# First layer of a two-layer network: the output projection of two attention branches with its weights stationary, summed transposed and turned to rows once a branch

**Trace summary.** The page is one execution under the profiler, slowest core; times in us unless marked ns, Lnnn a source line. Parts: engine busy times, 40 slices in busy tenths (PEclk is TensorE's granted clock), DMA queues, the critical chain, the costliest instruction groups (busy, mean ns, idle before and its releaser), DMA issues. The chain is left out here.

```text
span 559.5 us, 10540 instructions; the slowest of 8 cores (550.9 to 559.5 us)
## 1 busy us (share of the span) xinstructions
PE 512.4 (92%) x3500; PEld 452.5 (81%) x3500; DVE 396.6 (71%) x1009; ACT 334.2 (60%) x810; POOL 294.6 (53%) x335
## 2 busy tenths in 40 slices
PE   3868999999999899997999999999999996899995
PEld 3657879889888698896888888999999995476774
DVE  5876686676876676887777552799999895385452
ACT  2766775664895695885676443667766752045453
POOL 2256496253595575675655110777866762224441
PEclk9998999999999899997999999999999999799998
DMA  7670100300201402000002310899778720000000
GB/s 197 139 191 20 39 1 2 95 1 14 81 2 54 155 1 95 2 2 0 2 2 55 134 39 1 305 285 311 245 240 263 245 67 0 1 0 2 1 1 17
DMA packets 24601, 46.25 MB, mean 83 GB/s; under 512 B 3666, under 2 KB 17388, under 8 KB 24548
## 3 DMA queue, kind: packets, MB, share of 16 engines
q1 hardware_dynamic: 24548, 45.58, 26.7%
HBM read 45.35 MB, written 0.22 MB: 81 GB/s over the span
## 5 line engine op out<-in xcount | busy, mean ns | idle before, releaser
L812 ACT ACTIVATE l_pr<-l_pr,l_nm 120x964 f32<-120x964 f32 (+4 forms) x56 | 56.0, 999 | 27.8 <-DVE l_nm L986 27.4
L2060 POOL TENSOR_TENSOR e_gl<-e_gf,e_gh 128x212 fp32r<-128x212 f32 x56 | 49.9, 894 | 40.1 <-ACT e_gh L1933 40.0
L986 DVE CUSTOM_DVE_ANT_0 l_pr<-g_banks,g_mask 120x964 f32<-120x964 f32 (+3 forms) x48 | 55.2, 1151 | 19.3 <-PE g_banks L67 19.3
L65 PE MATMUL l_psO<-l_pth,l_vh 128*128 128x240 f32 (+1 forms) x192 | 57.4, 299 | 0.5 <-DVE l_ptl L992 0.5
L65 PE MATMUL g_banks<-e_xth,e_uhi 128*128 128x212 f32 x200 | 54.8, 274 | 0.2 <-DVE e_gf L1995 0.2
L1166 POOL TENSOR_SCALAR l_diag<-g_ident,l_rr 120x120 f32<-120x120 f32 x48 | 27.6, 586 | 52.0 <-DVE l_rr L1001 51.8
L67 PE MATMUL g_banks<-e_xth,e_ulo 128*128 128x212 f32 x200 | 54.8, 274 | 0.0
L820 ACT ACTIVATE l_pth<-l_psP 128x480 fp32r<-128x480 f32 (+2 forms) x78 | 39.2, 539 | 25.9 <-PE l_psP L635 25.9
L66 PE MATMUL g_banks<-e_xtl,e_uhi 128*128 128x212 f32 x200 | 54.7, 273 | 0.0
L66 PE MATMUL l_psO<-l_ptl,l_vh 128*128 128x240 f32 (+1 forms) x192 | 53.8, 280 | 0.0
L67 PE MATMUL l_psO<-l_pth,l_vl 128*128 128x240 f32 (+1 forms) x192 | 53.8, 280 | 0.0
(11 more groups left out here) (311 smaller groups left out, 1662.3 us busy)
## 6 DMA issues: line engine op xcount, KB each, us to landing
g_w_raw<-in_w_experts SPq DMA_DIRECT2D x28, 768.0 KB, 6.1
c_w_raw<-in_w_experts SPq DMA_DIRECT2D x8, 384.0 KB, 7.4
c_raw<-in_w_qkv_c SPq DMA_DIRECT2D x8, 328.0 KB, 6.1
l_wraw<-in_w_qkv_b SPq DMA_DIRECT2D x4, 512.0 KB, 4.4
l_woraw<-in_w_o_b SPq DMA_DIRECT2D x4, 512.0 KB, 5.1
l_wraw<-in_w_qkv_a SPq DMA_DIRECT2D x4, 512.0 KB, 6.4
l_woraw<-in_w_o_a SPq DMA_DIRECT2D x4, 512.0 KB, 3.9
c_lr<-in_lora SPq DMA_DIRECT2D x12, 112.0 KB, 5.8
```

Source lines behind the costliest of these rows:

```text
L65: pe.matmul(out, wh, xh, start=start, stop=False)
L812: act.activation(x, x, ACT.Exp, scale=-1.0, bias=nm[0:r, c:c + 1], accum_out=rs[0:r, s:s + 1]).then_inc(probs, 1)
L986: dve.tensor_tensor_reduce(out=pr[0:r, s % NPR, 0:n], in0=psS[0:r, 0:n], in1=m, scale=-1.0, scalar=BIG, op0=ALU.add, op1=ALU.min, accum_ou ...
L2060: pool.tensor_tensor(gl[:, n % G4, :], gf[:, n % G4, :], gh[:, n % G4, :].bitcast(F32), ALU.subtract).then_inc(g_lo, 1)
```

**Starting point.**

| what | value |
|---|---|
| time, median of 3 runs | 561.62 us (559.52 to 581.86) |
| span of the profiled execution, slowest core | 559.5 us (cores: 550.9 to 559.5) |
| TensorE busy, of the span | 512.4 us (92%) |
| VectorE / ScalarE / GpSimd busy | 396.6 / 334.2 / 294.6 us |
| VectorE, one 128x480 subtraction out of PSUM (L992) | 613 ns, 78 times |
| attention part of the first layer | 0 to about 346 us |

**Reference program.**

```python
attn = jnp.einsum('bhqk,bhkd->bhqd', weights, v)
attn = attn.transpose(0, 2, 1, 3).reshape(b, s, H * D)
return jnp.einsum('bsd,od->bso', attn, w_o)          # branch a -> s
...
o = jnp.einsum('bhqk,bhkd->bqhd', attn, v).reshape(Bx, Sx, H * HD)
x = o @ wo + residual                                 # branch b -> x2
residual = x
h = rmsnorm(x, ff_ln_w)
```

**Modification.**

`project` now keeps a block of `w_o` stationary (128 input features by 128 output features) and streams the 212 tokens of `o`: output features come out on the partitions, as two blocks of 212 columns in one bank. `add_out` adds a group's 128x424 result in one instruction to a transposed sum. Once a branch, TensorE turns the sum into rows (four transposes) and VectorE takes the rows out of PSUM, for branch b with the residual's addition: after group 3 (turned at step 36, taken at 37), and after group 7 (62 and 63, one step more than before). The transposed sum of branch b lies in `G["xt"]`, that of branch a in `G["s"]`, and the last turn's rows go to the bank `psO`.

```diff
@@ -225,7 +225,7 @@
     ORDER = (0, 1, 2, 3, "front", 4, 5)
     tiles = [(i, x) for i in range(NGR) for x in ORDER]
     S_ = len(tiles)
-    FIRST, END = -13, S_ + 7
+    FIRST, END = -13, S_ + 8
     RING = 2
     NPR = 3
     NPB = 4
@@ -246,6 +246,7 @@
     LATE_MUL = {46: (4, 0), 47: (4, 1), 49: (5, 0), 50: (5, 1), 53: (6, 0), 54: (6, 1), 60: (7, None)}
     LATE_ADD = {48: 4, 51: 5, 55: 6, 61: 7}
     X2_STATS, X2_NORMED, X2_TURNED, X2_COPIED = 38, 40, 41, 42
+    SUM_TURNED = {"sum_b": 36, "sum_a": 62}
     MASK_FIRST, NO_PRODUCTS = (1, 6), TILES * (NGR - 1) - 6
     KEY_GAINS, QUERY_GAINS = (1, 6), 10
     UP_EARLY = (58, 60, 61)
@@ -332,6 +333,8 @@
         fills += [("heads", 4 * i + r, 0) for i, r in at(TURN, s)]
         if early_group(O_MUL, s) is not None:
             fills.append(("out", early_group(O_MUL, s), 0))
+        if s == SUM_TURNED["sum_b"]:
+            fills += [("sum_b", t, 0) for t in range(len(SLOTS))]
         if s == X2_TURNED:
             fills += [("x2", t, 0) for t in range(len(SLOTS))]
     fill = {f: i for i, f in enumerate(fills)}
@@ -385,6 +388,7 @@
         filled, pt_hi, pt_lo = S.sem("filled"), S.sem("pt_hi"), S.sem("pt_lo")
         recip, diag_s, sums_out = S.sem("recip"), S.sem("diag"), S.sem("sums_out")
         pv, o_out, wo_in, added = S.sem("pv"), S.sem("o_out"), S.sem("wo_in"), S.sem("added")
+        sum_rows, turned_last = S.sem("sum_rows"), S.sem("turned_last")
         projected = S.sem("projected")
         ff_in, x2_var, x2_rs, x2_normed = S.sem("ff_in"), S.sem("x2_var"), S.sem("x2_rs"), S.sem("x2_normed")
         x2_turned, x2_copied = S.sem("x2_turned"), S.sem("x2_copied")
@@ -491,6 +495,14 @@
         def out_bank(i):
             return psP[fill["out", i, 0] % NPB] if i < HKV else psJ

+        def sum_of(i):
+
+            return G["xt"][:] if i < HKV else G["s"][:].rearrange("p u d -> p (u d)")[:, 0:KT * NS].rearrange("p (k n) -> p k n", k=KT)
+
+        def sum_bank(kind, t):
+
+            return psP[fill[kind, t, 0] % NPB][:, 0:HID] if kind == "sum_b" else psO[:, t * HID:(t + 1) * HID]
+
         def wait_projected(eng, i):

             if i < HKV:
@@ -509,6 +521,8 @@
                 eng.wait_ge(d_lo, x + 1)
             elif kind == "x2":
                 eng.wait_ge(x2_copied, x + 1)
+            elif kind == "sum_b":
+                eng.wait_ge(sum_rows, x + 1)
             else:
                 eng.wait_ge(added, x + 1)

@@ -669,13 +683,24 @@
                     else:
                         pe.wait_ge(copied, 6 * NGR)
                         pe.wait_ge(added, i)
-                for t in range(len(SLOTS)) if part is None else (part,):
-                    c, n = SLOTS[t]
+                for t in range(KT) if part is None else (part,):
                     for h in range(REP):
-                        mm = pe.matmul(out_bank(i)[0:n, t * HID:(t + 1) * HID], o_of(i)[:, h, c:c + n], woraw[:, h, :],
+                        mm = pe.matmul(out_bank(i)[:, t * NS:(t + 1) * NS], woraw[:, h, t * P:(t + 1) * P], o_of(i)[:, h, :],
                                        start=h == 0, stop=h == REP - 1)
                 if part != 0:
                     mm.then_inc(filled if i < HKV else projected, 1)
+
+            def turn_sum(kind, t):
+
+                o_, n = SLOTS[t]
+                if t == 0:
+                    pe.wait_ge(added, HKV if kind == "sum_b" else NGR)
+                if kind == "sum_b":
+                    wait_fill_used(pe, fill[kind, t, 0] - NPB)
+                for k in range(KT):
+                    mm = pe.transpose(sum_bank(kind, t)[0:n, k * P:(k + 1) * P], sum_of(HKV if kind == "sum_a" else 0)[:, k, o_:o_ + n],
+                                      G["ident"][:])
+                mm.then_inc(filled if kind == "sum_b" else turned_last, 1)

             def turn_x2(t):

@@ -727,6 +752,10 @@
                     turn_heads(i, r)
                 if early_group(O_MUL, s) is not None:
                     project(early_group(O_MUL, s), None)
+                for kind, at_step in SUM_TURNED.items():
+                    if s == at_step:
+                        for t in range(len(SLOTS)):
+                            turn_sum(kind, t)
                 if s == X2_TURNED:
                     for t in range(len(SLOTS)):
                         turn_x2(t)
@@ -1021,21 +1050,30 @@
                 wait_projected(dve, i)
                 if i:
                     dve.wait_ge(added, i)
+                if i == HKV:
+                    dve.wait_ge(q_tabs, 1 + 3 * len(SLOTS))
+                y = out_bank(i)[:, 0:KT * NS].rearrange("p (k n) -> p k n", k=KT)
+                dst = sum_of(i)
+                if i % HKV == 0:
+                    x = dve.tensor_copy(dst, y)
                 else:
-                    dve.wait_ge(k_tabs, 6)
-                    dve.wait_ge(q_tabs, 1 + 3 * len(SLOTS))
-                for t, (_, n) in enumerate(SLOTS):
-                    y = out_bank(i)[0:n, t * HID:(t + 1) * HID]
-                    dst = G["x2" if i < HKV else "s"][0:n, t, :]
-                    if i == HKV:
-                        x = dve.tensor_copy(dst, y)
-                    else:
-                        x = dve.tensor_tensor(dst, y, G["xn"][0:n, t, :] if i == 0 else dst, ALU.add)
+                    x = dve.tensor_tensor(dst, y, dst, ALU.add)
                 x.then_inc(added, 1)

+            def rows_of_sum(kind, t):
+
+                n = SLOTS[t][1]
+                y = sum_bank(kind, t)[0:n, :]
+                if kind == "sum_b":
+                    wait_filled(dve, (kind, t, 0))
+                    dve.tensor_tensor(G["x2"][0:n, t, :], y, G["xn"][0:n, t, :], ALU.add).then_inc(sum_rows, 1)
+                else:
+                    dve.wait_ge(turned_last, len(SLOTS))
+                    dve.tensor_copy(G["s"][0:n, t, :], y)
+
             def x2_statistics():

-                dve.wait_ge(added, HKV)
+                dve.wait_ge(sum_rows, len(SLOTS))
                 for t, (_, n) in enumerate(SLOTS):
                     dve.bn_stats(st2[0:n, t, :], G["x2"][0:n, t, :])
                 dve.drain()
@@ -1072,6 +1110,10 @@
                     add_out(early_group(O_ADD, s))
                 if s in LATE_ADD:
                     add_out(LATE_ADD[s])
+                for kind, at_step in SUM_TURNED.items():
+                    if s == at_step + 1:
+                        for t in range(len(SLOTS)):
+                            rows_of_sum(kind, t)
                 for i, r in at(NORM, s):
                     if i >= HKV:
                         mean(i, r)
```

**Effect.** New time over old: 0.9971, so close to no change.

The changed kernel took 560.62 us (median of 20 runs, 558.81 to 615.16), the kernel before 562.15 us in its 20 runs beside them. The ratio is 0.9971 with a 95% interval of 0.9959 to 0.9984: 1.6 us less, between 0.9 and 2.3. (Executions in which the cores of a die ran disturbed are left out of the ratio; they are the ones above 580 us.)

A forecast was written before the change was run, and what follows sets the result against it. TensorE was taken to bound the kernel where the change acts. Seven groups bring 3.6 us (80% of 4.5), less 0.6 and 0.5: 2.5 us net from about 560.5, so 558.0 us, between 555.0 and 562.0.

The forecast's parts named there:

- The starting time: Whole kernel: the forecast counted from about 560.5 us, the middle of the two lower times.
- The size of a projection's saving: Each group's projection on TensorE: 3.71 us falls to about 3.05, saving 0.65 us a group, 5.2 over eight.
- VectorE's shorter addition: Behind each projection: two additions of 0.75 us become one of about 0.6 us, counted as nothing because VectorE has slack.
- The share that comes through: Attention's first seven groups: 80% of 4.5 us saved, 3.6 us, comes through, since TensorE waits now and then.
- The turn of branch b's sum: In branch b: four added transposes, started every 0.1 us, cost 0.6 us on TensorE.
- The end of attention: Last projection to experts: transposes (0.6 us) and row copies (0.8 us) stand on the path, giving back 0.5 us.
- The warned-of way to the other side: Attention steps: VectorE's mask waits for the turned sum at 37 and 63, shorter projections only lengthen TensorE's waits; 562.5 us.

The follow-up runs named there:

- second series: The changed kernel timed once more with no edit, against the kernel before: 558.12 against 560.34 us, ratio 0.9967 (0.9951 to 0.9983).

**Why the prediction was wrong.**

The direction was right and the time lay in the range: 558.0 us was forecast, between 555 and 562, and 560.62 us was measured. What was wrong is the size, and behind it one step of the mechanism: that TensorE bounds the attention part throughout, so that four fifths of what it saves come off the end. The forecast stood 3.6 us below the median of the kernel before (561.62 us), and the kernel gained 1.6 us (0.9 to 2.3); a second series gained 1.9 us (ratio 0.9967), and the mean of the eight cores 1.3 us.

The main cause of the measured gain: a projection of a group takes 3.03 us of TensorE instead of 3.62 (the last one 3.13 instead of 3.71), and the addition behind it 0.60 us of VectorE instead of 0.75. For the first two groups both come off in full, 0.74 us each from one mask of the softmax on VectorE to the next. For the third and fourth group only 0.16 and 0.21 us do, because VectorE then waits for GpSimd. And the two turns, with a gap on VectorE that came with the new form, give back about 1.5 us.

Step by step:

- The starting time. The forecast was counted from 560.5 us, the middle of the two lower of three times. The sum of its terms was a gain of 2.5 us, but 1.1 us were added to it by starting below the median that the result is compared with. This was a slip of bookkeeping, and it is 1.1 of the 2.0 us by which the forecast gain was too large.
- The size of a projection's saving, 0.65 us. It measured 0.59 us (3.62 to 3.03), and 0.58 for the last (3.71 to 3.13). The prediction set the last projection's 3.71 us, whose final matmul takes 478 ns rather than 379, beside 3.05 us reckoned with a final matmul of 340 ns. So it is 4.7 us in all rather than 5.2. The Trainium skill (FP8 and Floating Point Precision, the item on true FP32) says that such a product is made in four passes through the array; the trace agrees in that each product is two matmul instructions, of which with 212 columns one starts every 0.18 us. An estimate from that page, two passes of 212 columns an instruction at 2.4 GHz, gives 0.177 us.
- VectorE's shorter addition, put at nothing because VectorE has slack. In the first two groups VectorE waited 2.1 us for the projection, then added, then went on to the mask that the next scores wait for. There its 0.15 us counted, as 0.74 is 0.59 + 0.15. (The 613 ns from which the addition was forecast is a mean over three widths, and 480 columns alone take about 0.65 us; the addition took the forecast 0.6 us all the same.)
- The share that comes through: of seven groups' saving of 4.5 us, 80% or 3.6 us. This is the step of the mechanism that failed. Read from mask to mask at equal clock, groups one to three brought 1.3 us (two of 0.74 and one of 0.16, less 0.3 given back in two later steps), the fourth 0.2, five to seven 1.15 (four of their six half projections brought 0.28 us each, the other two nothing, for a reason that is open): 2.65 us. TensorE was 97% busy from 100 to 215 us, and still it was not what the third and fourth group waited for. In the changed kernel VectorE waited there another 0.43 to 0.51 us for GpSimd after the projection was in. With half of every projection left out, another 11.5 us of TensorE, the stretch from the fourth to the fifth projection did not move (71.1 us), and of the whole only 7.8 us reached the experts. In that kernel VectorE waited 1.9 us in this place for two GpSimd additions of 1.3 us each, which prepare branch a's heads; its mask, later in its program order, could not come sooner.
- The turn of branch b's sum, priced at 0.6 us as four transposes. It cost 0.64 us in its own step, so the size was met; but part of that is a wait of 0.43 us for a bank ahead of the scores and the two row additions ahead of the mask. Another 0.28 us was lost in a later step, where VectorE stood idle between four small instructions on all 48 cores with the new form and on none of the 16 without it; what causes that is open. Together 0.9 us. The turn was not taken away by itself; the price is read from the traces.
- The end of attention, said to give back 0.5 us. It gave back 0.6 us (6.3 to 6.9 us, on every core). The prediction's own terms, 0.6 us of transposes and 0.8 us of copies behind 344.65 us, end at 346.05 and not at 345.8 us, which would be 0.8 us given back; so that 0.5 came near is luck. With the last turn and its copies left out the stretch fell to 5.7 us, and the mean of the cores by 0.9 us.

The sum of what was measured: 2.65 less 0.9 less 0.6 is about 1.1 us at equal clocks, beside 1.3 us by the mean of the cores and 1.6 us by the slowest.

That these come near each other is in part luck, as the sum leaves out effects as large as itself. Over two traces of each kernel, sixteen cores each, the experts' routing started not 1.1 but 2.3 us sooner (342.9 to 340.7 us). Between the third and the fourth projection ScalarE's wait for a load of weights fell from 1.7 to 1.1 us on average, and behind it TensorE fell to half speed on 4 of 16 cores before and on none with the change; together 1.0 us. Between the fourth and the fifth projection 10 of 16 cores had 6.8 us of half speed before and 3 of 16 with the change, which makes up for the 0.8 us that the stretch costs at equal clock: its mean is 70.9 us in both. Against that, the first projection started 0.5 us later (96.6 to 97.0 us), and TensorE fell to half speed just behind the end of attention on 4 of 16 cores before and on 10 with the change, at 1.7 us each in the experts. Whether the change causes these shifts or they differ by chance, no run here shows.

The rest of the difference between single traces is clock, and it misleads. The first trace of the changed kernel has TensorE at 0.81 of full speed for 23 to 30 us of the experts, on all cores, and the first of the kernel before has none; the experts took 128.2 and 124.4 us. A second trace of the kernel before has it too, on all cores, and needs 126.5 us. Over the timed runs of the second series both kernels had the same mean clock, 0.976. The Trainium skill (TensorE: Matmul & The Clock Gate, the HAM clock gate) has a limiter that takes a die to 13/16 of the clock, 0.8125, once three of its cores run dense matmuls, and holds it there while the load lasts. The level agrees with the 0.81 of the traces. The duration doesn't: in the profiled executions it came in stretches of 5 to 15 us with full speed between them, in none to four of the four pairs of cores. The measurement decides.

The warned-of way to the other side, that the mask on VectorE ties the steps and the shorter projections only lengthen waits, holds for the third and fourth group, and not for the first two. It put the time at 562.5 us; in those two groups it took some 0.8 us (twice 0.59 us saved on TensorE, of which 0.37 came through).

**What to carry to other kernels.**

An engine that is busy 97% of a stretch need not be the one that sets its length: look, step by step, for what the in-order engine behind it waits for next once this wait is gone (here GpSimd, 0.3 us behind TensorE), since a saving counts only up to that. Price an added step by what it holds up in the program order of each engine, the bank it waits for and the work set ahead of the next link of the loop, rather than by its own instructions. And take a second trace of the same kernel before explaining a difference in a part that the change doesn't touch.

**What the runs showed of the hardware.**

- A granted clock of 0.81, beside full and half speed, came and went in stretches of 5.3 to 15.2 us during the experts, the same in both cores of a pair, in six kernels; about 30 us of it cost 4 us (127.6 against 123.7 us for the experts).
- TensorE's intervals at half speed within attention lasted 3.4 or 6.8 us. Their place differs from core to core, so that one stretch of the same program took 70.2 or 71.3 us (of the changed kernel 69.4 us without such an interval, 70.7 to 71.0 with 3.4 us and 71.9 to 72.1 with 6.8 us); a comparison of stretches needs cores with the same clock.
- Behind a wait of TensorE of 1.9 us at the end of attention 10 of 16 cores fell to half speed, with 1.1 us of it filled by matmuls that nobody reads 0 of 8. Each fall cost 1.7 us in the experts. The length of the wait does not settle it: with the last turn left out the wait was 1.1 us and 6 of 8 cores fell, and the kernel before, with the same wait, had 4 of 16.
- ScalarE's wait for one load of the next group's weights near 187 us of the span varied from core to core: from 0.1 to 2.8 us before the change and from none to 2.6 us with it, 1.7 and 1.1 us on average over sixteen cores each. Where it was 2.2 us or more, TensorE fell to half speed behind it on four of the six cores of the kernel before, and those needed 41.3 to 41.9 us from the third to the fourth projection where the others needed 37.7 to 40.1 us. One such wait before and one with the change:

```profile
189.44 0.63 ACT L741 ACTIVATE l_wh<-l_wraw 128x512 fp32r<-128x512 f32 x1 [2.33 <-DMA l_wraw<-in_w_qkv_a]
```

```profile
187.71 0.63 ACT L770 ACTIVATE l_wh<-l_wraw 128x512 fp32r<-128x512 f32 x1 [1.98 <-DMA l_wraw<-in_w_qkv_a]
```
